# An eight-pass linear-attention kernel: the key-value products go from VectorE to GpSimd, decay and receptance of a tile lie in PSUM

**Profiler page.** One profiled execution on the slowest core, in us unless ns is written; L12 is line 12 of the kernel. 1 busy time (PEld: TensorE's weight loads), 2 busy tenths in 40 slices (PEclk: granted clock), 3 DMA queues, 4 the chain that ended last, 5 costly groups with the idle time before them and its releaser, 6 DMA issues.

```text
span 1828.3 us, 13030 instructions
## 1 busy us (share of the span) xinstructions
PE 1497.4 (82%) x4160; PEld 585.7 (32%) x4160; DVE 1701.9 (93%) x1942; ACT 507.1 (28%) x696; POOL 224.6 (12%) x166
## 2 busy tenths in 40 slices
PE   5757688888988888985889888888798887988849
PEld 2212233333432333332333333333243333433323
DVE  5899999999999999999899999999989999999951
ACT  1113231413323322332223323132231413323221
POOL 0011101111022100111001110121101110012000
PEclk9969799998999999998899989999899898998979
DMA  5335224552345413465334531455224551355411
GB/s 215 92 95 146 58 69 117 148 134 84 87 134 151 113 69 93 130 159 181 103 93 130 164 98 54 119 146 142 70 87 123 133 156 55 93 130 131 129 46 46
DMA packets 90338, 206.71 MB, mean 113 GB/s; under 512 B 6048, under 2 KB 6432, under 8 KB 84896
## 3 DMA queue, kind: packets, MB, share of 16 engines
q1 hardware_dynamic: 77552, 180.72, 36.3%
q10 hardware_dynamic: 12720, 25.17, 4.3%
HBM read 63.26 MB, written 8.39 MB: 39 GB/s over the span
## 4 chain that ended last, share of the span: by engine, by line
DVE 60%; issue 19%; PE 18%; DMA 1%; ACT 1%; SPq 0%; POOL 0%; DVEq 0%; POOLq 0%
DVE states L605 26%; DVE ring L614 12%; DVE ring L597 8%; PE work L774 6%; PE pbonus L844 3%; PE py L844 2%; PE py L853 2%; PE work L782 2%; DVE rt L557 1%; DVE stats L634 1%; DVE stats L730 1%; DVE xres L727 1%; DVE mix_k L550 1%; DVE xr L627 1%; DVE sx L544 1%
## 5 line engine op out<-in xcount | busy, mean ns | idle before, releaser
L605 DVE TENSOR_TENSOR_SCAN states<-wt,srow,ring 128x512 f32<-128x512 f32 x512 | 615.4, 1266 | 0.0
L515 POOL COPY states<-srow 128x4 f32<-128x4 f32 x128 | 199.2, 1556 | 1166.3 <-DVE ring L614 1166.3
L876 PE MATMUL py<-ring,cst 128*32 128x512 f32 x1024 | 165.8, 724 | 215.7 <-DVE ring L614 215.2
L597 DVE TENSOR_TENSOR ring<-ring,kt 128x1024 f32<-128x1024 f32 x256 | 301.5, 1221 | 0.1
L614 DVE TENSOR_TENSOR ring<-states,rt 128x1024 f32<-128x1024 f32 x256 | 299.7, 1213 | 0.0
L774 PE MATMUL work<-xa,wa 128*128 128x512 f32 x256 | 139.0, 691 | 3.1 <-DVE xa L563 3.1
L782 PE MATMUL work<-wf,ya 128*128 128x512 f32 x256 | 124.5, 637 | 5.2 <-DVE ya L587 5.2
L876 PEld LDWEIGHTS py<-ring,cst 128*32 128x32 f32 x1024 | 21.7, 114 | 321.1 <-DVE ring L614 286.8
L774 PE MATMUL work<-gate,wf 128*128 128x512 f32 x256 | 117.6, 605 | 5.6 <-DVE gate L550 5.6
L774 PE MATMUL work<-mix_v,wa 128*128 128x512 f32 x256 | 121.1, 617 | 0.2 <-DVE mix_v L563 0.2
L782 PE MATMUL work<-wf,kk 128*128 128x512 f32 x256 | 119.5, 613 | 0.0
(11 more groups left out here) (108 smaller groups left out, 1728.8 us busy)
## 6 DMA issues: line engine op xcount, KB each, us to landing
ring<-vt SPq DMA_DIRECT2D x512, 256.0 KB
wf<-in_weights_f SPq DMA_DIRECT2D x32, 1024.0 KB, 9.9
wa<-in_weights_a SPq DMA_DIRECT2D x8, 1024.0 KB, 12.6
out<-xres ACTq DMA_DIRECT2D x7, 1024.0 KB, 4.2
mix_k<-in_x ACTq DMA_DIRECT2D x4, 1024.0 KB, 8.2
xres<-in_x ACTq DMA_DIRECT2D x4, 1024.0 KB, 5.3
mix_k<-out ACTq DMA_DIRECT2D x4, 1024.0 KB, 8.9
xres<-out ACTq DMA_DIRECT2D x4, 1024.0 KB, 5.0
```

The lines of the kernel that those rows point to most:

```text
L515: nc.gpsimd.tensor_copy(states[:, :, 0], srow[:, c, VG * q:VG * q + VG]).then_inc(column_ready.sem, 1)
L597: nc.vector.tensor_tensor(part, part, kt[:, h:h + 1].broadcast_to([P, 2, T]), ALU.mult).then_inc(kv_done.sem, 1)
L605: nc.vector.tensor_tensor_scan(states[:, i, 1:], wt[:, h], ring[:, s, i], srow[:, c, VG * q + i:VG * q + i + 1], ALU.mult, ALU.add).then_i ...
L876: ins = nc.tensor.matmul(py[c % 2][Q * i:Q * (i + 1), :], cst[:, REDUCE, Q * q:Q * (q + 1)], ring[:, j % SLOTS, i], start=q == 0, stop=False)
```

**Starting point.**

- median of 3 runs: 1832.17 us (1826.86 to 1832.85)
- the profiled execution: 1830.1 us, its span 1828.3 us
- VectorE (DVE) busy: 1701.9 us, 93% of the span
- TensorE (PE) busy: 1497.4 us, 82%
- ScalarE (ACT) busy: 507.1 us, 28%
- GpSimd (POOL) busy: 224.6 us, 12%
- mean granted clock of TensorE: 0.922 of full speed
- chain that ended last: DVE 60%, issue 19%, PE 18%
- DMA queue of the ring (q1): 180.72 MB, 36.3% of 16 engines

**Reference program.**

```python
w = exp(-exp(time_decay + tanh(xw @ decay_w1) @ decay_w2))     # (L, H, S), H = 32, S = 16
r, k, v = xr @ Wr.T, xk @ Wk.T, xv @ Wv.T                       # (L, H, S)
def step(s, rkvw):                                              # over L = 512 tokens
    a = k[:, :, None] * v[:, None, :]                           # 16 x 16 per head
    out = einsum('bhk,bhkd->bhd', r, u * a + s)
    return a + w[..., None] * s, out
y = group_norm(outs) * silu(g)
x = x + y @ Wo.T
x = x + sigmoid(xr2 @ fWr.T) * (square(relu(xk2 @ fWk.T)) @ fWv.T)
```

**Modification.** The two key products of a group are issued by GpSimd, one group ahead of the scans, and so is the product of receptance and key for the bonus. ScalarE writes the decay and the receptance of the current tile to two PSUM banks, pw and pr, once the tile before has been worked through; the scans and the state products read them there. To have these banks, the work banks go from four to three, and the variance is computed into the bank of the key sums. The bonus is added to the key sums by VectorE (ysum) instead of by a matmul with the identity (add_bonus). The orders of jobs on TensorE, ScalarE and VectorE are changed to fit. The gated output of the feed-forward is multiplied in its PSUM bank. The diff, cut to its core:

```diff
-WORK = 4
+WORK = 3
...
-        rt = sb("rt", [P, 2, T])
+        rt = sb("rt", [P, T])
         vt = sb("vt", [P, 2, T])
-        wt = sb("wt", [P, 2, T])
+        wt = sb("wt", [P, T])
...
-        pvar = ctx.enter_context(nc.psum_tensor("pvar", [P, 512], F32))
+        pw = ctx.enter_context(nc.psum_tensor("pw", [P, 512], F32))
+        pr = ctx.enter_context(nc.psum_tensor("pr", [P, 512], F32))
...
             def leave_w(n, c):
-                leave(("w", n, c), wt[:, c % 2], ACT.Exp, exp_done, bias=va[:, TDECAY, c:c + 1])
+                done = w_ready.at(n, c)
+                if done > 0:
+                    act.wait_ge(w_ready.sem, done)
+                leave(("w", n, c), wt[:], ACT.Exp, exp_done, bias=va[:, TDECAY, c:c + 1])
+
+            def place_w(n, c):
                 act.wait_ge(exp_done.sem, exp_done.at(n, c + 1))
-                nc.scalar.activation(wt[:, c % 2], wt[:, c % 2], ACT.Exp, scale=-1.0).then_inc(w_ready.sem, 1)
+                if n > 0 or c > 0:
+                    act.wait_ge(scan_done.sem, scan_done.at(n, VG * GROUPS * c))
+                nc.scalar.activation(pw[:], wt[:], ACT.Exp, scale=-1.0).then_inc(w_ready.sem, 1)
+
+            def leave_r(n, c):
+                done = pr_ready.at(n, c)
+                if done > 0:
+                    act.wait_ge(pr_ready.sem, done)
+                    act.wait_ge(rk_ready.sem, rk_ready.at(n, c))
+                leave(("r", n, c), rt[:], ACT.Identity, r_ready)
+
+            def place_r(n, c):
+                act.wait_ge(r_ready.sem, r_ready.at(n, c + 1))
+                if n > 0 or c > 0:
+                    act.wait_ge(rs_ready.sem, rs_ready.at(n, 2 * GROUPS * c))
+                nc.scalar.activation(pr[:], rt[:], ACT.Identity).then_inc(pr_ready.sem, 1)
 
...
             def square(n, c):
-                act.wait_ge(y_ready.sem, y_ready.at(n, c + 1))
-                if c > 0:
-                    act.wait_ge(var_ready.sem, var_ready.at(n, c))
-                nc.scalar.activation(sq[:], py[c % 2][:], ACT.Square).then_inc(sq_ready.sem, 1)
+                act.wait_ge(ysum_ready.sem, ysum_ready.at(n, c + 1))
+                done = var_ready.at(n, c)
+                if done > 0:
+                    act.wait_ge(var_ready.sem, done)
+                nc.scalar.activation(sq[:], uv[:], ACT.Square).then_inc(sq_ready.sem, 1)
 
...
-                nc.scalar.activation(yn[:], pvar[:], ACT.Ln, bias=eps[:, 0:1]).then_inc(yln_done.sem, 1)
+                done = yg_ready.at(n, c)
+                if done > 0:
+                    act.wait_ge(yg_ready.sem, done)
+                nc.scalar.activation(yn[:], py[c % 2][:], ACT.Ln, bias=eps[:, 0:1]).then_inc(yln_done.sem, 1)
                 act.wait_ge(yln_done.sem, yln_done.at(n, c + 1))
-                nc.scalar.activation(yn[:], yn[:], ACT.Exp, scale=-0.5).then_inc(ystd_done.sem, 1)
+                nc.scalar.activation(py[c % 2][:], yn[:], ACT.Exp, scale=-0.5).then_inc(ystd_done.sem, 1)
 
...
+                leave_r(n, 1)
                 if after:
                     ffn_key(n - 1, 2)
-                leave_tile(n, "r", 1, rt, r_ready)
+                    ffn_key(n - 1, 3)
+                    receptance(n - 1, 0)
+                    receptance(n - 1, 1)
+                place_w(n, 1)
+                place_r(n, 1)
+
                 if after:
-                    ffn_key(n - 1, 3)
-
+                    receptance(n - 1, 2)
+                    receptance(n - 1, 3)
+                leave_w(n, 2)
                 square(n, 0)
+                leave_tile(n, "v", 2, vt, v_ready)
                 deviation(n, 0)
-                if after:
-                    receptance(n - 1)
-                act.wait_ge(rs_ready.sem, rs_ready.at(n, 2 * GROUPS))
-                leave_w(n, 2)
-                leave_tile(n, "v", 2, vt, v_ready)
...
+                place_w(n, 2)
+                place_r(n, 2)
+
...
+            def products(n, j):
+                c, q = j // GROUPS, j % GROUPS
+                s, h = j % SLOTS, c % 2
+                if q == 0:
+                    pool.wait_ge(k_ready.sem, k_ready.at(n, c + 1))
+                pool.wait_ge(vb_in[s].sem, vb_in[s].at(n, (j // SLOTS + 1) * VG * 16))
+                for i in range(2):
+                    part = ring[:, s, 2 * i:2 * i + 2]
+                    nc.gpsimd.tensor_tensor(part, part, kt[:, h:h + 1].broadcast_to([P, 2, T]),
+                                            ALU.mult).then_inc(kv_done.sem, 1)
+
+            def receptance_key(n, c):
+                pool.wait_ge(r_ready.sem, r_ready.at(n, c + 1))
+                done = bonus_sum.at(n, c)
+                if done > 0:
+                    pool.wait_ge(bonus_sum.sem, done)
+                nc.gpsimd.tensor_tensor(rk[:], rt[:], kt[:, c % 2], ALU.mult).then_inc(rk_ready.sem, 1)
+
             root(0, 0)
             for n in range(N):
-                for j in range(3 * GROUPS + 1):
+                products(n, 0)
+                receptance_key(n, 0)
+                for j in range(NGROUP):
                     column(n, j)
-                if n + 1 < N:
-                    root(n + 1, 0)
-                for j in range(3 * GROUPS + 1, NGROUP):
-                    column(n, j)
+                    if j == 3 * GROUPS and n + 1 < N:
+                        root(n + 1, 0)
+                    if j + 1 < NGROUP:
+                        products(n, j + 1)
+                        if (j + 1) % GROUPS == 0:
+                            receptance_key(n, (j + 1) // GROUPS)
                 root(n, 1)
...
+            def ysum(n, c):
+                dve.wait_ge(reduced.sem, reduced.at(n, GROUPS * (c + 1)))
+                dve.wait_ge(uv_ready.sem, uv_ready.at(n, c + 1))
+                nc.vector.tensor_tensor(uv[:], py[c % 2][:], uv[:], ALU.add).then_inc(ysum_ready.sem, 1)
+
             def ynorm(n, c):
                 dve.wait_ge(ystd_done.sem, ystd_done.at(n, c + 1))
-                nc.vector.tensor_tensor(yn[:], py[c % 2][:], yn[:], ALU.mult).then_inc(yn_ready.sem, 1)
+                nc.vector.tensor_tensor(yn[:], py[c % 2][:], uv[:], ALU.mult).then_inc(yn_ready.sem, 1)
...
             def group(n, j):
                 c, q = j // GROUPS, j % GROUPS
-                s, h = j % SLOTS, c % 2
-                if q == 0:
-                    dve.wait_ge(k_ready.sem, k_ready.at(n, c + 1))
-                dve.wait_ge(vb_in[s].sem, vb_in[s].at(n, (j // SLOTS + 1) * VG * 16))
-                for i in range(2):
-                    part = ring[:, s, 2 * i:2 * i + 2]
-                    nc.vector.tensor_tensor(part, part, kt[:, h:h + 1].broadcast_to([P, 2, T]),
-                                            ALU.mult).then_inc(kv_done.sem, 1)
+                s = j % SLOTS
                 if q == 0:
                     dve.wait_ge(w_ready.sem, w_ready.at(n, c + 1))
                 if j > 0:
                     dve.wait_ge(rs_ready.sem, rs_ready.at(n, 2 * j))
+                elif n > 0:
+                    dve.wait_ge(xr2_ready.sem, xr2_ready.at(n - 1, CT))
                 for i in range(VG):
                     dve.wait_ge(kv_done.sem, kv_done.at(n, 2 * j + i // 2 + 1))
-                    nc.vector.tensor_tensor_scan(states[:, i, 1:], wt[:, h], ring[:, s, i],
+                    nc.vector.tensor_tensor_scan(states[:, i, 1:], pw[:], ring[:, s, i],
                                                  srow[:, c, VG * q + i:VG * q + i + 1],
                                                  ALU.mult, ALU.add).then_inc(scan_done.sem, 1)
                 if q == 0:
-                    dve.wait_ge(r_ready.sem, r_ready.at(n, c + 1))
-                    nc.vector.tensor_tensor(rk[:], rt[:, h], kt[:, h], ALU.mult).then_inc(rk_ready.sem, 1)
+                    dve.wait_ge(pr_ready.sem, pr_ready.at(n, c + 1))
                 dve.wait_ge(column_ready.sem, column_ready.at(n, j + 1))
                 for i in range(2):
                     dve.wait_ge(scan_done.sem, scan_done.at(n, VG * j + 2 * i + 2))
                     nc.vector.tensor_tensor(ring[:, s, 2 * i:2 * i + 2], states[:, 2 * i:2 * i + 2, 0:T],
-                                            rt[:, h:h + 1].broadcast_to([P, 2, T]), ALU.mult).then_inc(rs_ready.sem, 1)
+                                            pr[:].unsqueeze(1).broadcast_to([P, 2, T]), ALU.mult).then_inc(rs_ready.sem, 1)
 
             def bonus_term(n, c):
                 dve.wait_ge(bonus_sum.sem, bonus_sum.at(n, c + 1))
-                if c > 0:
-                    dve.wait_ge(y_ready.sem, y_ready.at(n, c))
+                done = yn_ready.at(n, c)
+                if done > 0:
+                    dve.wait_ge(yn_ready.sem, done)
                 dve.wait_ge(v_ready.sem, v_ready.at(n, c + 1))
                 nc.vector.tensor_tensor(uv[:], pbonus[:], vt[:, c % 2], ALU.mult).then_inc(uv_ready.sem, 1)
...
                     group(n, GROUPS * c)
-                    if c > 1:
-                        ygate(n, c - 2)
+                    if c > 0:
```

(137 more changed lines are left out.)

8 lines of the change are left out of this document (2 added, 6 removed).

**Forecast.** VectorE was taken to set the pace in the recurrence, a group falling from 9.9 to 7.5 us: 1832 - 301 = 1531 us, plus 64 us of new waits, gives 1595 us, between 1540 and 1680.

**Effect.** The kernel now needs 6.5% less time.

The changed kernel takes 1713.35 us (median of 4 runs, 1711.73 to 1714.97) against 1832.51 us; the ratio is 0.9354, 95% interval 0.933 to 0.9378, so 6.5% or 119 us faster. The forecast was 1595 us with a range of 1540 to 1680: the right side, and half the size.

What follows compares the result with a forecast made beforehand.

Steps and rivals of the forecast that it cites:

- the change takes 301 us off VectorE's path: VectorE in the recurrence: key products (301.5 us) and receptance-key products (21.5 us) leave, 32 additions (22 us) come; 301 us less.
- a product with one PSUM operand costs no more: VectorE products: 684 against 671 ns with one PSUM operand, so scans and state products were to keep their length.
- the 1556 ns of GpSimd's four-element copy: GpSimd's column copy before the change: most likely time shut out while VectorE read two SBUF operands.
- the sharing mostly ends in the recurrence: GpSimd beside VectorE: being shut out by VectorE reading two SBUF operands was to end mostly in the recurrence.
- The limit set for GpSimd: GpSimd's pair of key products must stay under about 7 us beside a column copy; 4.5 us by the skill's figure.
- Waiting in the recurrence: New waits in the 128 groups of the recurrence: 0.5 us on each, 64 us by estimate.
- late sums on TensorE: TensorE's 87 us of work must fit in about 76; a late sum delays the DMA, then GpSimd, then the scans.
- The work bank fewer: One work bank fewer was to leave less slack in the recurrence; named beside the 0.5 us of waiting per group.

**Why the direction was right and the size wrong.**

The main cause of the gain: VectorE sets the pace of this kernel (93% busy before), and the key products left it. A group of the recurrence without extras went from 9.24 us between the first scans of two groups (720.79 to 730.03) to 7.09 us (677.52 to 684.61), 2.15 us, by estimate 275 us for 128 groups. The kernel before, then the changed one (start us, length us):

```profile
720.79 4.81 DVE L605 TENSOR_TENSOR_SCAN states<-wt,srow,ring 128x512 f32<-128x512 f32 x4
725.51 2.34 DVE L614 TENSOR_TENSOR ring<-states,rt 128x1024 f32<-128x1024 f32 x2
727.76 2.36 DVE L597 TENSOR_TENSOR ring<-ring,kt 128x1024 f32<-128x1024 f32 x2
730.03 4.81 DVE L605 TENSOR_TENSOR_SCAN states<-wt,srow,ring 128x512 f32<-128x512 f32 x4
```

```profile
677.52 4.81 DVE L662 TENSOR_TENSOR_SCAN states<-pw,srow,ring 128x512 f32<-128x512 f32 x4
682.25 2.33 DVE L670 TENSOR_TENSOR ring<-states,pr 128x1024 f32<-128x1024 f32 x2
684.61 4.81 DVE L662 TENSOR_TENSOR_SCAN states<-pw,srow,ring 128x512 f32<-128x512 f32 x4
```

With these products alone put back the kernel took 1867.56 us, against 1713.35 with them on GpSimd.

The main cause of the shortfall: about 164 us came back, in four places: 46 us of lengthened VectorE instructions, 53 us of scans waiting for GpSimd's products, 41 us of waits for the banks of decay and receptance (pw and pr, 37.8 + 3.5) and 24 us at the output projection. VectorE's busy time fell by 236.9 us with the 46 us in it, so 283 us of work left it, and -283 + 164 = -119, of 118 us measured; the changes of the other waits cancel. The largest part that one run took back is the refill of the ring: in a kernel at 1709.82 us, half the bytes in each refill gave 1650.21 us.

1. That the change takes 301 us off VectorE's path was too much, by about 18 us (283 left). The sum was made of recorded lengths, and consecutive VectorE instructions overlap by some 0.1 us in the records: a pair of key products took 2.36 us, but the scans began 2.27 us after its start. And the step from the state products to what follows grew from 2.25 to 2.36 us where the scans now follow at once. Starts from group to group show both; a sum of lengths doesn't.

2. That a product with one PSUM operand costs no more held: scans went from 1266 to 1262 ns and state products from 1213 to 1203 ns. What the banks buy was seen only as GpSimd's relief. With decay and receptance in SBUF and GpSimd's products beside them, the scans took 2108 ns and the kernel 2102.19 us. The Trainium skill, SBUF — State Buffer, section "Who interferes with whom", says that a VectorE instruction with two SBUF inputs contends with a GpSimd instruction that reads SBUF, and one with a single SBUF input doesn't; here the trace agrees on both sides, 2108 against 1262 ns. The forecast took the 1556 ns of GpSimd's four-element copy for time shut out; the copy takes 219 ns after.

3. The forecast had no term for VectorE being shut out. It said that the sharing mostly ends in the recurrence, and didn't ask which of VectorE's other instructions with two SBUF operands would lie beside the new products. The additions that end the mixing and the gated outputs did, for 46 us. With one operand of most of these in PSUM the kernel took 1686.17 us, 27 us less; 16 us had moved to the next such instruction.

4. The limit set for GpSimd held: the pair took 4.7 us (4.66 to 4.69 in the free stretches), under the 7 us that it had to stay below. The Trainium skill, GPSIMD Engine Reference, section "Elementwise — side-by-side cycle accounting", gives 4497 ns for an addition of 2048 float32 elements, by which the pair would take 4.5 us by estimate; the trace comes close.

5. Waiting in the recurrence was put at 64 us and came to 94 us (52.6 + 37.8 + 3.5), and the reason given for it, late sums on TensorE, was wrong. Once ScalarE wrote pw and pr earlier (item 6), the scans waited 80.4 us for products in a kernel of 1709.82 us. With half the matmuls of most projections left out of it they still waited 72.9 us, though TensorE then waited for VectorE at 114 of its 128 sums. With all matmuls and half the bytes in each refill they waited 30.0 us, and the kernel took 1650.21 us. A refill, the four DMAs of 1.05 MB together that fill one slot of the ring, takes 7.7 us at 136 GB/s. Before, groups of 9.24 us hid that; groups of 7.09 us can't, and a load of 1 MB beside the refill makes it 10 us. Another 26.5 us of the waits for products, seven of 3.8 us, were GpSimd's program order: GpSimd took the root of the next pass's variances first, which waited for VectorE. With the root moved behind the products, 1709.82 us became 1691.01.

6. ScalarE wrote the decay to pw only after two sigmoids, and the scans waited 37.8 us for it; the forecast had no term for that. With pw and pr written ahead of the sigmoids the wait went, but the kernel gained only 3.5 us, and 27.8 us more were waited for the products. Such waits are in parallel, and a wait's total isn't what its removal brings.

7. The work bank fewer was named as less slack, with no price of its own. It seems to have cost 24 us in one place: the output projection's fourth tile is computed late, and the wait behind it rose from 3.2 to 27.4 us. With the key products back on VectorE it stayed at 28.3 us, so it isn't theirs. That it is the bank's isn't shown: no run had four work banks.

The misses add up: 18 + 46 + 30 + 24 = 118 us, the 118 us between forecast and measurement (1713 - 1595).

**What to carry to other kernels.**

When the pacing engine gets faster, price every supply of its loop again at the new period, transfers first: the DMA at 7.7 us per group was invisible behind 9.24 us and was a limit at 7.09. When work goes to GpSimd, list the VectorE instructions with two SBUF operands that will lie beside it, and move an operand of each to PSUM, or the work to another moment; here that decided between 6.5% faster and 15% slower. Take the worth of a removed instruction from starts in the timeline, and expect a removed wait to be worth less than its total.

**What the runs showed of the hardware.**

- The exclusion between VectorE and GpSimd was seen instruction by instruction, also for scans and for scalar-tensor-tensor instructions: scans 1262 to 2108 ns, xr<-states,ya 743 to 1249 ns in the mean (2842 ns at most), and GpSimd's own products 2394 to 2922 ns.
- Spreading rows of SBUF over a slot by DMA ran at about 136 GB/s, with the 16 DMA engines busy for only about half of the time (740 to 750 us: share 0.53, 138 GB/s). Half the bytes in the same number of packets took 50 of the scans' 80 us of waits for products away.
- TensorE ran slower after some of its waits. After it had waited 2.50 us, a sum at 743.94 us took 1.93 us instead of 1.07 and the projection after it 5.36 us instead of 3.70; the granted clock is 0.66 in the mean from 740 to 750 us, so for part of this time it stood at the lower of the levels of 1.2 and 2.4 GHz. A sum at 617.84 us, after a wait of 2.62 us, took 1.07 us, so the last wait alone doesn't decide it. With 720 of 4,096 matmuls left out, the mean clock fell from 0.935 to 0.867.
